# A delta-rule kernel: the triangular solve in two 16x16 blocks joined on TensorE, gram products of unnormalised rows, and gates spread by DMA

## What was changed

The triangle of a chunk is solved as two diagonal blocks of 16x16 side by side (30 operations a span), and the block below is made by two products on TensorE (`join_first`, `join_second`) that VectorE adds in. The gram products read silu's output directly, before normalisation; 1/|k|^2 enters as a factor of beta, 1/|k| into v, and 1/|q| into the output gates. The gates are projected as 20 rows instead of 3 x 128, stored to DRAM and spread to 32 partitions a head by DMA. GpSimd's products of gate and average move from the loop over chunks to the spans. TensorE's loop over spans has the joins between the projections of the next span, and the gram of the next span after them.

```diff
--- before.py
+++ after.py
...
@@ -107,7 +108,7 @@
         QN = sb("QN", [P, NO * 8, CH])
         EM = sb("EM", [P, B, L])
         MX = sb("MX", [P, B, L])
-        W = [sb(f"W{i}", [P, 1024]) for i in range(11)]
+        W = [sb(f"W{i}", [P, 1056 if i in (8, 9) else 1024]) for i in range(11)]
         KQ = sb("KQ", [P, M, 64])
         TT = XG[:, :, :].rearrange("p t d -> p (t d)")
         token_ids = XG[:, :, D:DI].bitcast(mybir.dt.int32)
...
+        GR = 5 * H
+        gw = sb("gw", [P, GR])
         wo = sb("wo", [P, P])
-        mbias = sb("mbias", [P, 1])
+        gbias = sb("gbias", [P, 1])
...
         var = sb("var", [P, NT])
         rstd = sb("rstd", [P, NT])
-        rn = sb("rn", [P, 2, M])
-        beta = sb("beta", [P, NO * 8])
...
         def bt(i):
             return W[i][:, :].rearrange("p (b l) -> p b l", b=B)
-        qT, kT, vT, ga, gb, be = [bt(i) for i in range(6)]
-        qC, kC, vC, bC = [W[i][:, :].rearrange("p (m d) -> p m d", d=CH) for i in (6, 7, 8, 9)]
-
-        sqq, sqk = [W[i][:, :].rearrange("p (m d) -> p m d", d=CH) for i in (0, 1)]
-
-        AG = qC
-        TC = qC
-        RA = W[10][:, :].rearrange("p (j i) -> p j i", j=CH)
-        RT = W[9][:, :].rearrange("p (i c) -> p i c", c=CH)
-        prod = [W[6][:, 0:512], W[6][:, 512:1024]]
+        KQT = KQ[:, :, :].rearrange("p m x -> p (m x)").rearrange("p (k b l) -> p k b l", k=2, b=B)
+        sqq, RQ, vT, ga, gb = [bt(i) for i in range(5)]
+        chunked = lambda i: W[i][:, 0:1024].rearrange("p (m d) -> p m d", d=CH)
+        sqk, vC, kC, TC, Dk, AG = [chunked(i) for i in (0, 5, 6, 7, 8, 10)]
+        RA = W[8][:, 0:1024].rearrange("p (j i) -> p j i", j=CH)
+        RT = W[9][:, 0:1024].rearrange("p (i c) -> p i c", c=CH)
+        RAD, RTD = [W[i][:, :].rearrange("p (x r) -> p x r", x=2) for i in (8, 9)]
+        ZS = AG[:, :, 16:32]
+        beta_rows, beta, ss, s1, rr, r2, tn, vn = [small[:, n, :] for n in range(8)]
+        in_blocks = lambda a: a.rearrange("p (x i) (y c) -> p x i y c", x=2, y=2)
 
 
         chunks = lambda a, n=CH: a.rearrange("p (c d) -> p c d", d=n)
...
@@ -235,8 +239,9 @@
         w_scaled = sem("w_scaled")
         w_turned = sem("w_turned")
         w_taken = sem("w_taken")
-        NWT = 3 * KT + 4
-        NP = 12
+        NWT = 3 * KT + 2
+        NP = 8
+        W_IN = 16 * (6 + 5 + 1 + 1 + H)
 
         block = ctx.enter_context(nc.Block())
...
@@ -280,12 +285,12 @@
                 for n, (w, c) in enumerate(wsrc):
                     sp.dma_start(wraw[:, n, :], w).then_inc(w_in, 16)
                     sp.dma_start(craw[:, n, :], c).then_inc(w_in, 16)
-                for n, w in enumerate(("L0_attn_Wdec", "L0_attn_Wb", "L0_attn_Wmix")):
-                    for h in range(H):
-                        sp.dma_start(graw[CH * h:CH * h + CH, n, :], t[w][h:h + 1, :].broadcast_to([CH, D])).then_inc(w_in, 16)
+                for n, w in enumerate(("L0_attn_Wdec", "L0_attn_Wdec", "L0_attn_Wmix", "L0_attn_Wmix", "L0_attn_Wb")):
+                    sp.dma_start(graw[H * n:H * n + H, :], t[w]).then_inc(w_in, 16)
                 sp.dma_start(woraw, t["L0_attn_Wo"]).then_inc(w_in, 16)
...
                 for r in range(4):
-                    sp.wait_ge(s["returned"][r], 16 * SL * (E // 4))
+                    sp.wait_ge(s["returned"][r], 16 * SL * (k + 1) * (E // 4))
                 for grp in (turns if k == 0 else range(NG)):
                     g4 = slice(grp * TG, grp * TG + TG)
-                    sp.dma_start(XG[:, g4, 0:D], back_v[:, g4, :]).then_inc(sem(f"read{k}_{grp}"), 16)
+                    sp.dma_start(XG[:, g4, 0:D], back_v[:, g4, :]).then_inc(sem(f"read_{grp}"), 16)
+
+            def spread_gates(s):
+
+                sp.wait_ge(sem("proj_taken"), NP * s + 8)
+                sp.dma_start(gate_d[s].rearrange("r (b l) -> r b l", b=B), EM[0:GR, :, s * 512:s * 512 + 512]).then_inc(sem("gates_stored"), 16)
+                sp.wait_ge(sem("gates_stored"), 16 * s + 16)
+                if s:
+                    sp.wait_ge(sem("beta_turned"), s)
+                sp.dma_start(beta_rows, gate_d[s, 4 * H:5 * H, :].rearrange("h (x i) -> (h x) i", i=CH)).then_inc(sem("beta_in"), 16)
+                if s:
+                    sp.wait_ge(sem("averaged"), s)
+                for n, dst in ((1, gb), (0, ga)):
+                    for h in range(H):
+                        sp.dma_start(dst[CH * h:CH * h + CH].rearrange("p b l -> p (b l)"),
+                                     gate_d[s, H * n + h:H * n + h + 1, :].broadcast_to([CH, B * 512])).then_inc(sem(("ga_in", "gb_in")[n]), 16)
+                if s:
+                    sp.wait_ge(sem("em_mixed"), s)
+                for h in range(H):
+                    for b in range(B):
+                        sp.dma_start(MX[CH * h:CH * h + CH, b, s * 512:s * 512 + 512],
+                                     gate_d[s, 2 * H + h:2 * H + h + 1, b * 512:b * 512 + 512].broadcast_to([CH, 512])).then_inc(sem("mix_in"), 16)
 
             ffn_io(0)
+            with nc.allow_non_contiguous_dma(reason="rows of gates"):
+                for s in range(SG):
+                    spread_gates(s)
             ffn_io(1)
             with sp.Fori(0, NG) as g:
...
+                              KQT[:, 1].rearrange("p b (q x) -> p b q x", q=4)).then_inc(sem("q_kept"), 1)
+
+            def clear_solution(s, first):
+
+                if first:
+                    pool.wait_ge(sem("var_ready_a"), NT)
+                    g.memset(flat_rt, 0.0).then_inc(sem("rt_cleared"), 1)
+                else:
+                    pool.wait_ge(sem("d_ready"), s)
+                    for x in range(2):
+                        g.memset(in_blocks(RT)[:, x, :, x, :], 0.0).then_inc(sem("rt_cleared"), 1)
+                pool.wait_ge(sem("rt_cleared"), 1 if first else s * 2 + 1)
+                g.memset(flat_rt[:, 0:CH * CH:CH + 1], 1.0).then_inc(sem("rt_ready"), 1)
+
             def span(s, first):
 
-                pool.wait_ge(sem("silu_ready"), 6 * s + 6)
-                pool.wait_ge(sem("gates_ready"), 8 * s + 4)
+                keep_q(s)
+                clear_solution(s, first)
+                if first:
+                    pool.wait_ge(sem("xn_turned_a"), NG)
+                pool.wait_ge(sem("k_chunked"), s + 1)
+                g.tensor_copy(VKA[:, ds(s * M, M), CH:64], kC).then_inc(sem("k_kept"), 1)
+
+                pool.wait_ge(sem("gb_in"), 64 * s + 64)
+                pool.wait_ge(sem("proj_taken"), NP * s + 6)
                 g.tensor_tensor(gb, gb, vT, ALU.mult).then_inc(sem("gv_ready"), 1)
-
-                pool.wait_ge(sem("v_chunked"), s + 1)
-                g.tensor_copy(VKA[:, ds(s * M, M), 0:CH], vC).then_inc(sem("v_kept"), 1)
-
-                pool.wait_ge(sem("norms_ready"), s + 1)
-                g.tensor_tensor(kC, kC, rn[:, 1, :].unsqueeze(2).to_broadcast([P, M, CH]), ALU.mult).then_inc(sem("k_normed"), 1)
-                if not first:
-                    g.memset(flat_rt, 0.0).then_inc(sem("rt_cleared"), 1)
-                    pool.wait_ge(sem("rt_cleared"), s)
-                pool.wait_ge(sem("k_normed"), s + 1)
-                g.tensor_copy(VKA[:, ds(s * M, M), CH:64], kC).then_inc(sem("k_kept"), 1)
-                if not first:
-                    g.memset(flat_rt[:, 0:CH * CH:CH + 1], 1.0).then_inc(sem("rt_ready"), 1)
-                pool.wait_ge(sem("kq_ready"), 2 * s + 2)
-                g.tensor_copy(QN[:, ds(s * M, M), :], KQ[:, :, CH:64]).then_inc(sem("qn_kept"), 1)
-                if not first:
-                    mask(s - 1)
-
-            def mask(s):
 
                 pool.wait_ge(sem("a_copied"), 4 * s + 4)
                 a = VKA[:, ds(s * M, M), 64:96]
                 g.tensor_tensor(a, a, triu[:, :].unsqueeze(1).to_broadcast([P, M, CH]), ALU.mult).then_inc(sem("a_masked"), 1)
 
+                pool.wait_ge(sem("vn_ready"), s + 1)
+                g.tensor_tensor(VKA[:, ds(s * M, M), 0:CH], vC, vn.unsqueeze(2).to_broadcast([P, M, CH]), ALU.mult).then_inc(sem("v_scaled"), 1)
+
+                pool.wait_ge(sem("averaged"), s + 1)
+                pool.wait_ge(sem("mix_in"), 128 * s + 128)
+                em, mx_ = EM[:, :, ds(s * 512, 512)], MX[:, :, ds(s * 512, 512)]
+                g.tensor_tensor(em, em, mx_, ALU.mult).then_inc(sem("em_mixed"), 1)
+                pool.wait_ge(sem("rq_ready"), 2 * s + 2)
+                g.tensor_tensor(mx_, mx_, RQ, ALU.mult).then_inc(sem("rq_mixed"), 1)
+                pool.wait_ge(sem("rq_mixed"), s + 1)
+                g.tensor_tensor(mx_, RQ, mx_, ALU.subtract).then_inc(sem("rq_left"), 1)
+
             span(0, True)
...
@@ -459,19 +503,13 @@
                     pool.wait_ge(sem("chain_done"), o * 4 - 4)
                 g.tensor_copy(KA[r], VKA[:, ds(o * 8, 8), CH:96]).then_inc(sem("second_kept"), 1)
 
-            def gates(o, r):
-                if not (isinstance(o, int) and o < 2):
-                    pool.wait_ge(sem("mixed_ready"), o - 1)
```

(327 more changed lines are left out.)

62 lines of the change are left out of this document (33 added, 29 removed).

## The computation

```python
x = x + 0.5 * ffn(layernorm(x))      # 8 experts, one chosen per token, capacity 512
x = x + attn(layernorm(x))
x = x + 0.5 * ffn(layernorm(x))
```

```python
q, k, v = (silu(causal_conv4(h @ W.T)) for W in (Wq, Wk, Wv))
beta, gamma = sigmoid(h @ Wb.T), sigmoid(h @ Wdec.T)          # one number per head and token
q, k = q * rsqrt(sum(q*q) + 1e-6), k * rsqrt(sum(k*k) + 1e-6)
attn = -(beta*k) @ k.T, strictly lower
for i in range(1, 32):                                         # forward substitution
    attn[i, :i] += attn[i, :] @ attn[:, :i]
attn += eye;  u = attn @ (beta*v);  w = attn @ (beta*k)
per chunk:  a = tril(q @ k.T);  u_new = u - w @ S;  o = q @ S + a @ u_new;  S = S + k.T @ u_new
ema[t] = gamma*ema[t-1] + (1-gamma)*v[t]
mix = sigmoid(h @ Wmix.T + mix_bias);  o = (1-mix)*o + mix*ema
out = (o * rsqrt(mean(o*o) + 1e-5) * onorm_w) @ Wo.T
```

## Where the time went without the edit

| | us |
|---|---|
| median of 3 runs | 628.75 (627.98 to 628.96) |
| profiled execution, span | 627.2, 625.4 |
| VectorE busy, TensorE busy | 364.0, 328.8 |
| GpSimd busy, ScalarE busy | 261.9, 149.4 |
| L410 GpSimd product gb x v, 4 of them, mean | 5.704 |
| L465, L466, L474 GpSimd in the loop over chunks, means (410 to 467 us) | 0.613, 0.726, 0.723 |
| L1235 state addition, mean of 11 before 400 us | 0.323 |

### Profiler output for the unedited kernel

The page is one execution under the profiler, slowest core; times in us unless marked ns, Lnnn a source line. Parts: engine busy times, 40 slices in busy tenths (PEclk is TensorE's granted clock), DMA queues, the critical chain, the costliest instruction groups (busy, mean ns, idle before and its releaser), DMA issues. The chain is left out here.

```text
span 625.4 us, 15833 instructions
## 1 busy us (share of the span) xinstructions
PE 328.8 (53%) x6100; PEld 230.9 (37%) x6100; DVE 364.0 (58%) x1281; ACT 149.4 (24%) x262; POOL 261.9 (42%) x304
## 2 busy tenths in 40 slices
PE   0852056406999999860300067778878472007600
PEld 0741033303444545330300036767777472005400
DVE  6696001129664799999999932477776668001105
ACT  1212012202983632432100001322223220003200
POOL 4037717730022512562583023455644007745760
PEclk9999998756999999895565576899999855558865
DMA  9811123241000000030000000000000001131319
GB/s 234 258 49 51 55 80 97 90 132 32 1 1 0 2 1 3 0 69 0 2 0 0 1 2 3 2 1 0 0 0 0 17 1 47 54 102 59 110 51 268
DMA packets 42159, 29.31 MB, mean 47 GB/s; under 512 B 11280, under 2 KB 36752, under 8 KB 42128
## 3 DMA queue, kind: packets, MB, share of 16 engines
q1 hardware_dynamic: 38032, 20.49, 12.3%
q0 software_dynamic: 4096, 8.43, 4.0%
HBM read 14.15 MB, written 14.75 MB: 46 GB/s over the span
## 5 line engine op out<-in xcount | busy, mean ns | idle before, releaser
L608 PE MATMUL bank<-XNT,cw 128*128 128x512 f32 (+1 forms) x192 | 88.5, 617 | 3.6 <-ACT W L827 2.8
L391 POOL DMA_INDIRECT expert_rows<-XG,VKA x64 | 62.0, 969 | 65.3 <-DVE XG L1060 50.4
L398 POOL DMA_INDIRECT token_rows<-W x64 | 61.3, 957 | 42.5 <-DVE W L1087 23.6
L608 PEld LDWEIGHTS bank<-XNT,cw 128*128 128x128 f32 x192 | 37.1, 197 | 49.4 <-issue 44.6
L410 POOL TENSOR_TENSOR W<-W 128x1024 f32<-128x1024 f32 x4 | 22.8, 5704 | 77.2 <-ACT W L830 77.2
L562 PE MATMUL bank<-ident,W 128*128 128x128 f32 x64 | 12.9, 336 | 79.0 <-DMA W<-expert_rows 79.0
L1200 DVE TENSOR_TENSOR W<-W 128x16 f32<-128x16 f32 (+14 forms) x240 | 53.8, 263 | 0.3
L1195 DVE TENSOR_TENSOR W<-W 128x16 f32<-128x16 f32 (+14 forms) x240 | 52.6, 258 | 0.4
L523 PE MATMUL bank<-ident,VKA 128*128 128x128 f32 x96 | 23.1, 391 | 51.9 <-DVE VKA L973 27.5
L562 PEld LDWEIGHTS bank<-ident,W 128*128 128x128 f32 x64 | 9.2, 171 | 92.4 <-DMA W<-expert_rows 63.0
L700 PE MATMUL bank<-W 32*32 32x64 f32 x1024 | 28.7, 224 | 21.3 <-DVE W L1241 21.3
(11 more groups left out here) (191 smaller groups left out, 850.2 us busy)
## 6 DMA issues: line engine op xcount, KB each, us to landing
W<-expert_rows SPq DMA_DIRECT2D x16, 258.0 KB, 2.7
XG<-token_rows SPq DMA_DIRECT2D x16, 256.0 KB, 4.8
expert_rows<-XG SPq DMA_DIRECT2D x8, 258.0 KB, 7.4
X<-in_L_attn_hidden_states SPq DMA_DIRECT2D x4, 512.0 KB, 5.7
token_rows<-W SPq DMA_DIRECT2D x8, 256.0 KB, 5.7
out_x<-X SPq DMA_DIRECT2D x8, 256.0 KB, 3.5
VKA<-in_L_ffn_W SPq DMA_DIRECT2D x16, 64.0 KB, 1.9
expert_rows<-XG,VKA POOLq DMA_INDIRECT x64, 2.3
```

What stands on the lines that cost most here:

```text
L391: g.indirect_dma_start(slots_d, bass.IndirectOffsetOnAxis(ap=sidx[:, n:n + 1], axis=0), XG[:, n, :], None).then_inc(s["scattered"], 16)
L398: g.indirect_dma_start(back_d, bass.IndirectOffsetOnAxis(ap=XE[e % 4][:, c, D:DI].bitcast(U32), axis=0), EO[e % 4][:, c, :], None).then_in ...
L608: last = mm(ps[n % 4][:, :], cw[:, kind * KT + j, :], XNT[:, b, ds(s * 512 + j, 512)], start=j == 0, stop=j == KT - 1)
```

## Timing with the edit

The kernel now needs 4.1% more time.

The kernel takes 652.89 us (650.93 to 654.04, 4 runs) against 628.37 us before: ratio 1.041, 95% interval 1.0382 to 1.0439, slower by 24.5 us. The profiled execution spans 652.3 us against 625.4.

A forecast was written before the change was run, and what follows sets the result against it. VectorE was taken to bound the kernel from 217 to 364 us, with spans becoming serial after the change. A later loop over chunks (+6 us), GpSimd hindering (+3) and savings in that loop (-4) gave +5: 634 us, range 620 to 646.

The forecast's parts named there:

- The order of work: Loop over spans: solve, first join, gates, second join and gram become serial, 41 us from one gram's end to the next.
- the length of that serial period: Loop over spans: 10.2 us to the solve, solve 16.4, joins 4.1 each, gates 1.9, gram 4.3; 41.3 used per period.
- the hindrance by GpSimd: GpSimd does six products a span instead of two beside VectorE; mutual hindering was put at +3 us.
- TensorE's joins, gate rows and gram: On TensorE per span: joins 4.1 us each, gates 1.9, gram 4.3, from 130 of 256 records in 2.08 us.
- the start of the first solve: Before the loop over spans: the first gram starts about 4 us earlier and ends at 206 us.
- the forecast's 370: After the last solve (356.5 us) and both joins at half clock, the loop over chunks starts at about 370, not 364: +6 us.
- the 16.4 of the prediction: VectorE's solve: 30 dependent operations at 0.30 us, 9 us; with sign product, RA and two turns back 16.4 us.
- The loop over chunks: Two of six GpSimd operations go there, beside a state addition stretched to 443 ns from 323: -4 us.

## Review

### Why the prediction was right in its direction and wrong in its size

The prediction was 634 us (620 to 646), slower; the kernel takes 652.89. The order of work, joins and gram one behind the other, was foreseen. The step that failed is the length of that serial period: 41.3 us were taken, 54.7 is the mean of the three measured. Two sizes were wrong: the hindrance by GpSimd, which had no place in the period and 3 us for the whole kernel, is worth 19; and TensorE's joins, gate rows and gram, taken at 14.4 us a span, measured 21.3 in the first period. A third step, the start of the first solve, was wrong the other way.

**The main cause** of the slowdown is that the 16x16 blocks are joined by two products on TensorE which stand between one span's solve and the next span's gram. The joins and the gram share one tile, so the gram is not copied before the joins are done, and VectorE has little to do meanwhile: in a period of 54.5 us it waits 11.6 us for the joins and about 10 for gram, sums and roots. With the 32x32 solve put back on VectorE and the joins gone, all else as changed, the kernel took 624.83 us, 28 us less and 0.4% below the kernel before, although VectorE then does its 120 small operations a span again. The prediction named this serial order, and that step was right. The 28 us here and the 19 of the three GpSimd products below are not to be added: each is what the kernel gains when that alone is taken out.

**When the first solve starts.** The prediction put the end of the first gram at 206 us, "about 4 us earlier" than before. It ends at 180.9. The projections from 179 to 205 us in the timeline of the kernel before belong to the second span, which the old order ran ahead of the first gram. This error was 25 us in the kernel's favour: with the right start the same sum would have given about 609 us, and "faster". That the direction came out right is luck: the next items happened to be larger than this one.

**The period.** The prediction took 41.3 us from solve to solve (its terms add up to 41.0); measured are 54.3, 56.5 and 53.3 (a solve's first operation starts at 195.43, 249.75, 306.29 and 359.63), 40 us more in three periods. With 4.4 us more up to the first solve and 5.4 more behind the last, and less the 25 us of the early start, this makes the 24.9 us by which the stage ended after the forecast's 370. The terms of the first period, forecast and measured: solve 16.4 and 20.7; first join 4.1 and 5.0; copy and gate rows 1.9 and 3.5; second join 4.1 and 4.7; gram 4.3 and 8.1; from there to the next solve 10.2 and 12.4.

**GpSimd beside VectorE** was taken at 3 us and is worth 19. The prediction priced it from one GpSimd product that stretches to 5.7 us beside VectorE, and did not ask which VectorE operations would stand beside the new products. They are released by the end of the scans, and so start with the solve. The solve's first operation (L1266, the sign product) takes 3.01 us instead of 1.23, and an addition of 30 columns 2.36 instead of 0.21. With these three products on 8 of 512 columns the kernel took 633.91 us, both rows were back, and a solve took 15.7 us: the 16.4 of the prediction had the operations right and left out what would stand beside them. Those 19 us do not hold the scans: beside GpSimd's product of 1/|k| with v (L473) the two scans take 4.21 us, and 3.32 where that product is a copy. The timeline of GpSimd and VectorE in the changed kernel shows that one waits for the other's end:

```profile
251.64 3.36 POOL L480 TENSOR_TENSOR MX<-MX,W 128x1024 f32<-128x1024 f32 x1
252.80 1.98 DVE L1269 STREAM_TRANSPOSE W<-W 128x1024 f32<-128x1024 f32 x1
254.90 0.19 DVE L1276 TENSOR_TENSOR prod<-W 128x30 f32<-128x30 f32 x1
255.07 2.35 POOL L482 TENSOR_TENSOR MX<-W,MX 128x1024 f32<-128x1024 f32 x1
255.13 2.36 DVE L1279 TENSOR_TENSOR W<-W,prod 128x30 f32<-128x30 f32 x1
```

The addition starts 0.06 us behind L482 and ends 0.07 us behind it; the turn beside L480 takes its usual 1.98 us. The Trainium skill, in "SBUF — State Buffer", section "SBUF: two separate sides", states that a VectorE instruction with two inputs in SBUF and a GpSimd instruction that reads SBUF share one pair of ports, that whichever starts first has it for its whole length, and that the other waits. These rows agree, the unhindered turn with its one input included.

**Joins, gate rows and gram on TensorE** were taken from the first 130 of a gram's 256 records in the kernel before, 2.08 us at full clock (the profile shows two records for each fp32 product). Two things were left out. The first is the waits between records. The other 126 records of that same gram came after a wait of 0.79 us (from 239.16, 1.98 us), so that the whole took 4.9 us and not 4.1 to 4.3. The first join of a span has longer ones, of 1.1 to 2.5 us, and wherever the order of the changed kernel is kept it is 4.9 to 5.3 us long at either clock: reached at 0.50 its first 215 records took 3.07 us and the wait behind them 1.37, while with extra products up to its first record 203 records took 1.88 us at 1.00 and the wait 2.12. The profile puts these waits down to "issue"; whether TensorE then lacks instructions, no run shows. With the gram moved ahead of the joins such a wait grew to 5.24 us in a stretch with the DMA engines half busy.

The second is the granted clock, as a share of 2.4 GHz. In the changed kernel it was at 0.50 (1.2 GHz) over the first join and the projection of the 20 gate rows (four records in 3.5 us, twice the 1.89 us of the first span), and the gram behind the joins took 8.1, 9.6 and 7.8 us at 0.65, 0.50 and 0.75 instead of 4.9 at 1.00. It isn't the gates' DMA: with 1 MB less of it per span the three grams took 24.4 us instead of 25.6 and the kernel 651.17.

Nor is it only the idle time ahead of the joins, 5.8 us in the second pass, in which the clock does fall: in the variant where TensorE was busy up to the join's first record it fell from 1.00 to 0.50 inside the join's own wait of 2.12 us, the gate rows still took 3.6 us and the gram 8.4. With the three GpSimd products small, a join that started 1 us behind the projections shows the same fall in its wait of 2.2 us. Nor did small products always bring it down at once: in one of the last joins 250 records and a wait of 2.5 us passed at 1.00 before the clock fell; in another it fell while the records still ran. So the joins, their small products with the waits among them, go along with the fall, and no run separates the products from the waits. Where no joins came before it, the same gram ran at 1.00 and took 5.4 us. The Trainium skill ("TensorE: Matmul & The Clock Gate", section "HAM oscillation — how this bites in real kernels") tells of a kernel whose short groups of products have waits for DMA between them and which finds the clock low again after each wait; these rows agree in kind, with waits put down to issue in place of DMA. Unused products put in behind the projections did not pay: the kernel took 660.68 us. That is no clean test of a held clock, since they ended 2.4 to 8.2 us before three of the four joins.

**The order alone** is thus not the whole price of the joins. With the gram moved ahead of the joins, no work left out, the kernel took 623.25 us: 30 us gained, yet far from the 595 that had been expected from VectorE's work, because TensorE's two joins then took up to 22 us, of which its products were busy for 8.

**The loop over chunks** was right in size and not in its reason. With two of six GpSimd operations gone, what follows the last product with beta takes 257.4 us instead of 261.3, 4 us as forecast. But the forecast had them from state additions that GpSimd no longer stretches, and all 64 of these take 24.3 us instead of 24.7. What shrank on VectorE in that loop is its wait for TensorE's products ahead of the turns (35.7 us instead of 38.8) and one group of 16 additions (6.7 us instead of 8.8); which of these carried the 4 us is not shown.

### What to carry to other kernels

Before an engine's work is shortened by handing a part to another, draw the order of the next iteration's work behind that part: a helper on the critical path with a shared tile costs its own time and everything queued behind it. Check for each moved GpSimd product which VectorE instruction it will start beside, since one small addition can wait out the whole product (2.36 us instead of 0.21 here). Take the length of a group of small products from its first to its last record, waits included, and not from the busy time of a part. And place every row of a timeline in its iteration before using it as a start: here one span was taken for another, and the error was as large as the effect.
